# A graph layer with two norms on one core: moments, quotients and reciprocals in PSUM, and a new order of VectorE's steps

### What is the reference?

```python
q = (x[src] @ Wq).reshape(e, 8, 16); k = (x[dst] @ Wk)...; v = (x[dst] @ Wv)...   # 400,000 edges
att = exp(clip(sum(q * k, -1), -10, 10))
attNorm = segment_sum(att, src, 12500)[src]
res = segment_sum(att / (attNorm + 1e-8) * v, src, 12500) + x       # [12500, 128]
y = (res - mean(res)) * rsqrt(var(res) + 1e-6) * ln_scale + ln_bias # first norm
out = layernorm(x + y, eps=1e-5)                                    # second norm
```

### What was edited?

Three things. The epsilons are no longer added by VectorE: the one of the denominators (1e-8) is in `acc` from the start, set by a second memset of GpSimd, and those of the norms are the bias of ScalarE's square root. The reciprocals of all 784 denominators of a node's row are taken in one operation ahead of the first chunk and kept in PSUM; the quotients and the moments are kept in PSUM too. VectorE's order of steps in a chunk is new: quotient, the coefficients of the first norm of c-1 and of the second norm of c-3, the add of x, the statistics of both norms, the aggregation of both.

```diff
+        recips = psum[:, 0:NB * H].rearrange("p (b h) -> p b h", b=NB)
+        quotient = psum[:, 2 * CH:2 * CH + XC * D].rearrange("p (b h e) -> p b h e", b=XC, h=H)
+
+        def moments(u, o):
+            n = (4 if o == 6 else 5) * CH + u * 2 * XC
+            return psum[:, n:n + 2 * XC].rearrange("p (b s) -> p b s", s=2)
...
-        STEPS_1, STEPS_2 = 6, 2
+        STEPS_1, STEPS_2 = 3, 1
...
+            link(pool.memset(eps[:, 0:1], 1e-6))
+            link(pool.memset(eps[:, 1:2], 1e-5))
...
+            pool.memset(acc[:, :].rearrange("p (b w) -> p b w", w=WD)[:, :, D:WD], 1e-8).then_inc(acc_zero, 1)
...
-                    pool.wait_ge(chain_1, c * STEPS_1 + 4)
+                    pool.wait_ge(chain_1, c * STEPS_1 + 2)
...
-                act.activation(stat(u)[:, :, o + 2], stat(u)[:, :, o + 1], ACT.Sqrt).then_inc(std, 1)
+                e = eps[:, 0:1] if o == 6 else eps[:, 1:2]
+                act.activation(stat(u)[:, :, o + 2], moments(u, o)[:, :, 1], ACT.Sqrt, bias=e, scale=1.0).then_inc(std, 1)
...
+                    if new:
+                        root(u, 6, var1, std1, c)
                     if old or u >= 2:
                         root(v, 16, var2, std2, c - 2)
-                    if new:
-                        root(u, 6, var1, std1, c)
...
-                    ins = dve.bn_aggr(stat(u)[:, b, o:o + 2], stat(u)[:, b, o - 6:o])
-                ins.then_inc(chain, 1)
-
-            def add_eps(u, o, eps, chain, n, done):
-                dve.wait_ge(chain, n)
-                dve.tensor_scalar(stat(u)[:, :, o + 1], stat(u)[:, :, o + 1], eps, None, ALU.add).then_inc(done, 1)
...
+                    ins = dve.bn_aggr(moments(u, o)[:, b, :], stat(u)[:, b, o - 6:o])
+                ins.then_inc(done, 1)
+
+            def coefficients(u, o, std, inv, coef, c):
                 dve.wait_ge(std, c + 1)
                 dve.reciprocal(stat(u)[:, :, o + 3], stat(u)[:, :, o + 2]).then_inc(inv, 1)
                 dve.wait_ge(inv, c + 1)
-                dve.scalar_tensor_tensor(stat(u)[:, :, o + 4], stat(u)[:, :, o], -1.0, stat(u)[:, :, o + 3],
+                dve.scalar_tensor_tensor(stat(u)[:, :, o + 4], moments(u, o)[:, :, 0], -1.0, stat(u)[:, :, o + 3],
                                          ALU.mult, ALU.mult).then_inc(coef, 1)
```

More of the change, by code:

```diff
@@ L90, in build @@
         ones = sb("ones", [P, P], f32)
+        eps = sb("eps", [P, 2], f32)
         w_all = sb("w_all", [P, 3 * D], f32)
@@ L155, in build @@
         inv1, inv2 = sem("inverse_1"), sem("inverse_2")
+        recip_done = sem("denominators_inverted")
         var1, std1, coef1, norm1, res2, var2, std2, coef2, norm2 = (sem(n) for n in (
@@ L376, in _ @@
             pool.wait_ge(acc_zero, 1)
+            pool.memset(acc[:, :].rearrange("p (b w) -> p b w", w=WD)[:, :, D:WD], 1e-8).then_inc(acc_zero, 1)
+            pool.wait_ge(acc_zero, 2)
             base = steps[0]
@@ L906, in _ @@
             base_v = steps_v[0]
-            dve.wait_ge(acc_zero, 1)
+            dve.wait_ge(acc_zero, 2)
             products(0, 0, 16 * G)
@@ L965, in bn, with aggregate @@
                 ins.then_inc(chain, 1)
-            def aggregate(u, o, chain, n):
+            def aggregate(u, o, chain, n, done):
                 dve.wait_ge(chain, n)
@@ L971, in aggregate @@
                 for b in range(XC):
-                    ins = dve.bn_aggr(stat(u)[:, b, o:o + 2], stat(u)[:, b, o - 6:o])
-                ins.then_inc(chain, 1)
-            def add_eps(u, o, eps, chain, n, done):
-                dve.wait_ge(chain, n)
-                dve.tensor_scalar(stat(u)[:, :, o + 1], stat(u)[:, :, o + 1], eps, None, ALU.add).then_inc(done, 1)
-            def inverse(u, o, std, inv, c):
+                    ins = dve.bn_aggr(moments(u, o)[:, b, :], stat(u)[:, b, o - 6:o])
@@ L981, in inverse @@
+                ins.then_inc(done, 1)
+            def coefficients(u, o, std, inv, coef, c):
                 dve.wait_ge(std, c + 1)
                 dve.reciprocal(stat(u)[:, :, o + 3], stat(u)[:, :, o + 2]).then_inc(inv, 1)
-            def shift(u, o, inv, coef, c):
                 dve.wait_ge(inv, c + 1)
-                dve.scalar_tensor_tensor(stat(u)[:, :, o + 4], stat(u)[:, :, o], -1.0, stat(u)[:, :, o + 3],
+                dve.scalar_tensor_tensor(stat(u)[:, :, o + 4], moments(u, o)[:, :, 0], -1.0, stat(u)[:, :, o + 3],
@@ L988, in shift @@
                                          ALU.mult, ALU.mult).then_inc(coef, 1)
-            def step(c, u, i, previous, old, new, extra):
-                v, w = (u + 2) % 4, (u + 3) % 4
-                n1, n2 = c * STEPS_1, (c - 2) * STEPS_2
+            dve.reciprocal(recips, acc[:, :].rearrange("p (b w) -> p b w", w=WD)[:, :, D:WD]).then_inc(recip_done, 1)
[4 more added lines that the diff above has]
+                v, w, z = (u + 2) % 4, (u + 3) % 4, (u + 1) % 4
@@ L995, in step @@
                 if new:
                     sums = acc[:, bass.ds(c * (XC * WD), XC * WD)].rearrange("p (b w) -> p b w", b=XC)
[L997 to L1000, removed]
-                if new:
-                    dve.wait_ge(chain_1, n1 + 1)
-                    dve.reciprocal(recip, recip).then_inc(chain_1, 1)
@@ L1004, in step @@
-                if previous:
-                    shift(w, 6, inv1, coef1, c - 1)
+                    r = recips[:, bass.ds(c * XC, XC), :]
[5 more added lines that the diff above has]
+                    coefficients(z, 16, std2, inv2, coef2, c - 3)
@@ new lines, in step @@
+                if new:
+                    if loop or c >= 4:
[5 more added lines that the diff above has]
+                    dve.wait_ge(chain_1, c * STEPS_1 + 2)
+                    bn(u, res(u), 6, chain_1)
@@ L1009, in step @@
                 if new:
[L1010 to L1015, removed]
-                if old:
[L1017 to L1034, removed]
+                    aggregate(u, 6, chain_1, c * STEPS_1 + 3, var1)
+                if old:
+                    aggregate(v, 16, chain_2, (c - 2) * STEPS_2 + 1, var2)
             for c in range(4):
-                step(c, c, None, c >= 1, c >= 2, True, 0)
+                step(c, c, None)
             with dve.Fori(1, FIN // 4) as i:
                 for u in range(4):
[L1040 to L1044, removed]
+                    step(4 * i + u, u, i)
+            for c in range(FIN // 4 * 4, FIN + 3):
+                step(c, c % 4, None, 16 if c == FIN - 1 else 0)
 _INS = ["x", "src", "dst", "L0_gnn_qTrans", "L0_gnn_kTrans", "L0_gnn_vTrans", "L0_gnn_ln_scale", "L0_gnn_ln_bias"]
-POOL_CONSTS = 10
+POOL_CONSTS = 12
 def kernel(**inputs):
```

### What did one profiled run look like?

One profiled execution on the slowest core, in us unless ns is written; L12 is line 12 of the kernel. 1 busy time (PEld: TensorE's weight loads), 2 busy tenths in 40 slices (PEclk: granted clock), 3 DMA queues, 4 the chain that ended last, 5 costly groups with the idle time before them and its releaser, 6 DMA issues.

```text
span 4966.6 us, 90485 instructions
## 1 busy us (share of the span) xinstructions
PE 2866.8 (58%) x17001; PEld 2576.3 (52%) x17002; DVE 3804.2 (77%) x8861; ACT 1705.6 (34%) x4942; POOL 3166.0 (64%) x3288
## 2 busy tenths in 40 slices
PE   0212646666666666666666666666666666666640
PEld 0211325656655665566655666556655556555630
DVE  9999997777777777777777777777777777777668
ACT  7776432222222222222222222222222222222225
POOL 0000017777777777777777777777777777777745
PEclk9655877787787778777787777887788787787755
DMA  1000223333333333333333333333333333333462
GB/s 35 0 0 4 86 65 105 105 105 105 105 105 105 105 105 105 105 105 105 105 105 105 105 105 105 105 105 105 105 105 105 105 105 105 105 105 105 100 70 81
DMA packets 208263, 458.72 MB, mean 92 GB/s; under 512 B 53994, under 2 KB 104678, under 8 KB 208102
## 3 DMA queue, kind: packets, MB, share of 16 engines
q0 software_dynamic: 154752, 422.78, 30.8%
q1 hardware_dynamic: 53478, 35.58, 2.4%
HBM read 438.90 MB, written 19.25 MB: 92 GB/s over the span
## 4 chain that ended last, share of the span: by engine, by line
DVE 25%; POOL 23%; issue 22%; DMA 21%; PE 5%; DVEq 2%; ACT 2%; POOLq 1%; ACTq 0%; SPq 0%
POOL kv L393 23%; DMA kv<-kv_rows,ring 20%; DVE keys L728 5%; DVE keys L729 5%; DVE acc L887 5%; PE psum L649 3%; DVE wgt L879 2%; DVE att L872 1%; PE psum L660 1%; DVE att L867 1%; DVE keys L977 1%; ACT onehotT L514 1%; DVE keys L964 1%; PE psum L593 1%; DVE keys L744 1%
## 5 line engine op out<-in xcount | busy, mean ns | idle before, releaser
L393 POOL DMA_INDIRECT kv<-kv_rows,ring x3224 | 3055.2, 948 | 1255.0 <-issue 836.4
L649 PE MATMUL psum<-q_nodes,onehotT 128*128 x6448 | 1208.7, 345 | 1403.0 <-ACT onehotT L514 1400.3
L649 PEld LDWEIGHTS psum<-q_nodes,onehotT 128*128 128x128 f32 x6448 | 1017.2, 240 | 1591.7 <-issue 1591.7
L660 PE MATMUL psum<-wgt,onehot 128*128 128x136 f32 x6448 | 1313.1, 366 | 8.0 <-DVE wgt L879 8.0
L863 DVE TENSOR_TENSOR prod<-kv,psum 128x512 f32<-128x512 f32 x806 | 554.0, 687 | 927.7 <-DMA kv<-kv_rows,ring 814.2
L660 PEld LDWEIGHTS psum<-wgt,onehot 128*128 128x128 f32 x6448 | 1182.6, 266 | 9.0 <-DVE wgt L879 9.0
L507 ACT ACTIVATE psum<-att 128x32 f32<-128x32 f32 x806 | 162.0, 201 | 2888.3 <-DVE att L872 2074.4
L887 DVE TENSOR_TENSOR acc<-acc,psum 128x136 f32 x3224 | 939.9, 292 | 137.1 <-DVE acc L887 49.6
L879 DVE TENSOR_TENSOR wgt<-kv,psum 128x512 f32<-128x512 f32 x806 | 550.2, 683 | 65.5 <-issue 35.4
L854 DVE TENSOR_TENSOR onehot<-psum,ring 128x512 bf16<-128x512 f32 x806 | 550.5, 683 | 0.4 <-ACT psum L507 0.3
L867 DVE TENSOR_REDUCE att<-prod 128x32 f32<-128x512 f32 x806 | 547.0, 679 | 0.1
(11 more groups left out here) (103 smaller groups left out, 1188.9 us busy)
## 6 DMA issues: line engine op xcount, KB each, us to landing
kv<-kv_rows,ring POOLq DMA_INDIRECT x3224
kv_rows<-wgt SPq DMA_DIRECT2D x98, 128.0 KB, 1.7
kv<-in_x SPq DMA_DIRECT2D x26, 448.0 KB, 4.4
out<-keys SPq DMA_DIRECT2D x13, 448.0 KB, 3.3
acc<-in_src SPq DMA_DIRECT2D x1, 1562.5 KB, 6.7
acc<-in_dst SPq DMA_DIRECT2D x1, 781.5 KB, 9.7
acc<-in_dst SPq DMA_DIRECT2D x1, 781.0 KB, 8.2
kv<-in_x SPq DMA_DIRECT2D x2, 384.0 KB, 3.7
```

Of the source, the lines that this page charges most:

```text
L393: pool.indirect_dma_start(kv[:, j, t, :], None, kv_dram, bass.IndirectOffsetOnAxis(ap=ring[:, j, R_IDX, t:t + 1], axis=0)).then_inc(gather ...
L649: ins = pe.matmul(bank(2 + j % 2)[:, t * D:(t + 1) * D], onehotT[:, j % 2, t * P:(t + 1) * P], q_nodes[:, bass.ds(at[t], D)], start=True, ...
L660: ins = pe.matmul(seg(j, t), onehot32[:, j % 2, t * P:(t + 1) * P], wgt[:, j % 2, t, :], start=True, stop=True)
```

### How fast was the old version?

| what | value |
|---|---|
| time, median of 3 runs | 4962.27 us (4960.95 to 4963.69) |
| the profiled execution's own time | 4969.8 us |
| its span | 4966.6 us |
| busy: VectorE, GpSimd, TensorE, ScalarE | 77%, 64%, 58%, 34% |
| last accumulation ends, closing stage starts | 4804.4 us |
| stretch 4860 to 4890 (30 us): VectorE, GpSimd, ScalarE busy | 29.3, 18.3, 17.2 us |
| add of x (L1021) of two chunks in turn starts at | 4865.87, 4876.72 us |
| the last chunk's add of x starts at | 4941.76 us |

### Faster or slower?

New time over old: 0.9938, so faster.

The changed kernel takes 4931.59 us (median of 4 runs, 4929.79 to 4932.97) against 4962.98 us for the kernel before on the same chip (4 runs, 4960.95 to 4964.01): ratio 0.9938, 95% interval 0.9926 to 0.995, that is 31.4 us less. The profiled execution took 4932.07 us, its span 4928.8.

A forecast was written before the change was run, and what follows sets the result against it. Only the closing stage, about 162 us, changes; there the reload of x bounds a chunk at 8.9 us. Savings of about 20 (ten chunks), 5 (first four steps) and 2.5 (drain) make 27 us: 4935 us, range 4918 to 4947.

The forecast's parts named there:

- its three terms: Closing stage: about 20 us saved by ten chunks, about 5 by the first four steps, about 2.5 by the final drain.
- the epsilon adds' 1717 ns each: Closing stage: 28 adds on seven elements cost VectorE 48.1 us, claimed to be waiting for GpSimd, not work.
- GpSimd's three operations of a chunk: Closing stage: three at 2.07 us each, claimed to fit under VectorE's chunk of about 7.3 us.
- The reason as it was put: Closing stage: a VectorE operation with only SBUF operands was claimed to wait until GpSimd's operation is over.
- VectorE's own work of a chunk: Closing stage: two tensor operations, two statistics, two aggregations, four small steps and gaps, claimed at about 7.3 us.
- the reload of x: Closing stage: chunk c+4 loads only after norm 2 of c; the add waits, 17.7 us per two chunks, 8.9 each.
- the four small steps: Closing stage: VectorE's small operations in each chunk, counted together with the gaps in the 7.3 us.
- the ten chunks: Closing stage: ten chunks at 8.9 us instead of 10.85, claimed to save about 20 us.
- the first four steps: Start of the closing stage: claimed to save about 5 us, after subtracting the reciprocals of all 784 sums.
- the drain after the last add: End of the closing stage: claimed to save about 2.5 us.
- The one long reciprocal: Ahead of the first chunk: all 784 sums' reciprocals at once, claimed to take 4 to 6 us.
- The way to the other side: Indirect gathers' loop before the closing stage: its 4,100 us grow by 1%, the kernel ends at 4975 us; slower: 0.02.

### Why was the prediction right?

Forecast were 4935 us in a range of 4918 to 4947 and a gain of 27 us (its three terms add up to 27.5); measured were 4931.6 us and 31.4 us.

The main cause of the outcome: VectorE and GpSimd kept each other waiting in the closing stage, and the change ends that, mostly by putting one operand of each two-tensor operation into PSUM. With the same instructions and the same order but those operands in SBUF the kernel took 4951.6 us, so 20 us of the 31.4 hang on the place. Removing only the two epsilon adds of a chunk from the kernel before, which the profile charges with 48 us, gained 9.0 us: 31.7 us of the wait moved to the shift of seven elements, which went from 218 to 1350 ns. The 11 us that the place doesn't explain are not split further: they hold the epsilon adds, the one reciprocal in place of 14, and the order of steps with its cost.

Four rows of the trace before, which the first three points read:

```profile
4811.30 0.17 DVE L977 TENSOR_SCALAR keys<-keys 128x7 f32<-128x7 f32 x1
...
4865.87 1.06 DVE L1021 TENSOR_TENSOR keys<-keys,kv 128x896 f32<-128x896 f32 x1
...
4866.04 2.82 POOL L415 TENSOR_TENSOR keys<-keys,prod 128x896 f32<-128x896 f32 x1 [3.86 <-ACT keys L549]
...
4870.17 0.18 DVE L982 RECIPROCAL keys<-keys 128x7 f32<-128x7 f32 x1
```

Point by point:

- That the epsilon adds' 1717 ns each were waits for GpSimd: right. An add and GpSimd's operation ended within 0.02 us of each other in the trace before, and the first such add, at 4811.30 when GpSimd's operation had ended at 4811.22, took 0.17 us. The Trainium skill, SBUF — State Buffer, section "Who interferes with whom", says that VectorE contends with GpSimd in its two-port modes, which `tensor_scalar` can enter, or with two SBUF inputs beside a GpSimd instruction that reads SBUF, and that the second to issue is blocked for the whole instruction. The traces agree: the epsilon add (one SBUF input, `tensor_scalar`) took 2.06 us, and shifts and quotients with two SBUF inputs took up to 1.89 and 2.85 us when GpSimd was busy.
- That GpSimd's three operations of a chunk take 2.07 us each after the change: right, and the multiplication by the scale fell to that from 2655 ns. What had held it up was not the epsilon adds but VectorE's add of x: with only the epsilon adds removed it still took 2668 ns, and in the trace before it began 0.17 us behind an add of x with two SBUF inputs and took 2.82 us.
- The reason as it was put, "an operation of VectorE with only SBUF operands waits", was too wide. Reciprocals and statistics, with one input, read and write SBUF alone and weren't held up: a reciprocal took 0.18 us at 4870.17 in the trace before, under GpSimd's add from 4868.94 to 4871.01. It did no harm to the sum, since the operations that do wait were all changed.
- VectorE's own work of a chunk, about 7.3 us: 0.8 us too much. Two adds that wait for nothing stand 6.5 us apart. Between them the four small steps, with the gaps, took 0.7 us where the sum had left 1.2. The statistics and aggregations took 3.7 us where it had 4.0, because a row of the profile begins up to 0.1 us before the one ahead of it ends, so durations added up say too much.
- That the reload of x becomes the new limit, with 8.9 us a chunk (x of chunk c+4 is loaded behind the store of chunk c, which needs ScalarE's second norm of c): right in kind, a little too long in size. The add waited 3.8 to 4.2 us for it in every second chunk. Of the forecast 17.7 us for two chunks, the part from ScalarE's start to x came out at 10.9 (10.8 forecast) and the part from an add to ScalarE's next start at 6.2 (6.9 forecast), for the reason of the point before: 17.05 us, 8.5 a chunk. With reload and store out of the add's way the kernel took 4911.4 us and the chunk 6.5.
- The terms of the sum: the ten chunks gave 23.1 us (20 forecast; from the fourth add to the last it is 85.4 us against 108.4), the first four steps 7.0 (5 forecast), the drain after the last add 2.9 (2.5 forecast), together 33.0 in the traces and 31.4 in the medians. All three were sized too small, the ten chunks most of all, by 3.1 us. The one long reciprocal took 5.06 us, inside the 4 to 6 forecast.
- The order of the steps was not judged by itself. It costs: with the old order and the rest of the change the kernel took 4924.3 us, a chunk 7.6 us. The new one puts the other norm's statistics and the next quotient between an add and ScalarE's next start, 6.2 us instead of 4.1, and that stretch is part of the round from an add, over ScalarE's second norm and the reload of x, to the add two chunks later.
- The way to the other side, a slower stage of gathers ahead, didn't come: the last accumulation ended at 4799.6 us against 4804.4, and between 4797.9 and 4801.2 us in the other kernels traced.

### What carries over to other kernels?

An instruction on seven elements that takes 2 us is waiting, not working: look at what runs beside it and whether the two end together, and don't count its busy time as a gain, since the next instruction of that kind inherits the wait. Where VectorE and GpSimd work side by side, try one input of every two-tensor operation of VectorE in PSUM: here that was worth 20 us. And before an engine is made faster, follow the buffer ring once around: here a load that had been hidden by 2.9 us a chunk became the limit and kept 20 us of the gain.

### What did the runs show of the hardware?

The wait goes both ways, and it counts as busy time on both engines: GpSimd's 2.07 us operation took 2.92 us when it began during VectorE's quotient. VectorE gets in between two operations of GpSimd that follow each other at once: with only the epsilon adds gone a shift began at 4862.07, ended at 4863.52, and GpSimd's add ended at 4863.49 with the next one started at 4863.45. A reciprocal of 784 elements of a partition took 5061 ns (6.5 ns an element) and one of 56 took 480 ns, where an add of two tensors took 1091 ns for 896 elements (1.2 ns an element); with its result in SBUF the long reciprocal took 5053 ns.
